# Weighting the expert results before they are stored, and adding the two choices on TensorE

### Which function is being tuned?

```python
def _L1_ffn_ref(x, Wg, Wu, Wd, Wr):
    flat = x.reshape(bsz * seq_len, dim)
    router_probs = jax.nn.softmax(flat @ Wr, axis=-1)
    topk_vals, topk_idx = jax.lax.top_k(router_probs, TOP_K)
    topk_vals = topk_vals / jnp.sum(topk_vals, axis=-1, keepdims=True)
    combine = jnp.sum(jax.nn.one_hot(topk_idx, N_EXPERTS, dtype=flat.dtype) * topk_vals[..., None], axis=1)
    output = jnp.zeros_like(flat)
    for e in range(N_EXPERTS):
        gated = jax.nn.silu(flat @ Wg[e]) * (flat @ Wu[e])
        output = output + combine[:, e:e + 1] * (gated @ Wd[e])
    return output.reshape(bsz, seq_len, dim)
...
x = x + _layernorm(_L1_ffn_ref(_layernorm(x, axis=-1), L1_ffn_Wg, L1_ffn_Wu, L1_ffn_Wd, L1_ffn_Wr), axis=-1)
```

### What was edited?

The two weights of a token are computed earlier and stored as two more columns of x3row_dram, so that each gather brings them with the row. In the expert part VectorE picks, with two small instructions per tile, the weight that belongs to each slot, and multiplies by it in the instruction that takes the product out of PSUM. The scatter's places are computed anew so that the 4 rows that one partition loads for a group lie together in y_dram. The last stage's loads are all issued at once, one of 512 KB per group, into the space of the expert weights; TensorE adds the two choices by two matmuls with the identity into one of two PSUM banks; VectorE takes the statistics from PSUM and multiplies by the factor and adds to X in one instruction; GpSimd computes the shift, and ScalarE adds it. The loops of this stage are unrolled.

```diff
@@ -96,8 +96,8 @@
 
         x1row_dram = nc.dram_tensor("x1row_dram", [T * P, ROWS], F32, kind="Internal").ap()
         sum_dram = nc.dram_tensor("sum_dram", [T * P, D], F32, kind="Internal").ap()
-        x3row_dram = nc.dram_tensor("x3row_dram", [T * P, D], F32, kind="Internal").ap()
-        y_dram = nc.dram_tensor("y_dram", [2 * T * P + NT * P, D], F32, kind="Internal").ap()
+        x3row_dram = nc.dram_tensor("x3row_dram", [T * P, D + 2], F32, kind="Internal").ap()
+        y_dram = nc.dram_tensor("y_dram", [2 * T * P + NT * P + W, D], F32, kind="Internal").ap()
 
         CON = ("wa", "wxp", "wdt", "bdt", "alog", "wout", "dp", "ident", "wg0")
         LATER = ("blk", "tri", "bits", "low_bit", "pcol", "tile128", "emask", "wqkv", "gamma", "wo", "wr",
...
@@ -246,7 +245,12 @@
         off = sb("off", [P, 4, E1])
         offi = sb("offi", [P, E1], I32)
         top = sb("top", [P, 2, T])
-        wts = sb("wts", [P, 2, T])
+        wts = sb("wts", [P, T, 2])
+        wrow = sb("wrow", [P, 4])
+        is_of = sb("is_of", [P, 2, NT])
+        sidx0 = sb("sidx0", [P, NT], I32)
+        place_bits = sb("place_bits", [P, 2, NT], I32)
+        ysum = wgu[:].rearrange("p n (c w) -> p n c w", c=2)
         slot = sb("slot", [P, 2, T])
         sloti = sb("sloti", [P, 2, 2, T], I32)
         ftile = sb("ftile", [1, NT, E1])
...
@@ -497,11 +502,13 @@
             for s in range(GR + lag):
                 step(lambda d: Group(0, s + d) if 0 <= s + d < GR else None)
 
+        SCORES = 16 * 2 * NB
+        g_y = [(s_x[c], 16 * NB) for c in range(CH)] + [(a_rowst, 16 * NB * CH), (a_scst, SCORES * CH),
+                                                        (d_acc[0], 16 * CH), (d_acc[1], 16 * CH)]
         block = ctx.enter_context(nc.Block())
         x_d = inp["x"].rearrange("(b c j p) d -> c p b j d", b=NB, c=CH, j=J, p=P)
         row_d = x1row_dram.rearrange("(b c j p) d -> c b p j d", b=NB, c=CH, j=J, p=P)
         sum_d = sum_dram.rearrange("(b c j p) d -> c p b j d", b=NB, c=CH, j=J, p=P)
-        SCORES = 16 * 2 * NB
         Xv = X[:, :, :, :].rearrange("p b c (j d) -> p c b j d", j=J)
 
         @block.sync
...
@@ -549,7 +556,7 @@
                         sp.dma_start(wd, inp["wd"]).then_inc(s_w1, 16)
             groups(sp, load_sums, 0, 0, 2)
 
-            row3_d = x3row_dram.rearrange("(g j p) d -> g p j d", j=J, p=P)
+            row3_d = x3row_dram.rearrange("(g j p) d -> g p j d", j=J, p=P)[:, :, :, 0:D]
 
             def store_rows(at):
                 g = at(0)
...
@@ -559,25 +566,27 @@
                                  row[:, g.b]).then_inc(q_rowst[g.b], 16)
             groups(sp, store_rows, 0, 0, 0)
 
+            sp.wait_ge(f_weights, LEAD + 2)
+            for u in range(2):
+                sp.wait_ge(q_rowst[u], LEAD + 16 * CH)
+            sp.dma_start(x3row_dram.rearrange("(t p) d -> p t d", p=P)[:, :, D:], wts[:]).then_inc(f_wst, 16)
+
             for q in range(4):
                 sp.wait_ge(f_st[q], 16 * ((NT - q + 3) // 4))
-            y_l = y_dram[0:2 * T * P, :].rearrange("(c g j p) d -> g p c j d", c=2, j=J, p=P)
+            y_l = y_dram[0:2 * T * P, :].rearrange("(c g p j) d -> g p c (j d)", c=2, j=J, p=P)
             out_l = outs[0].rearrange("(g j p) d -> g p j d", j=J, p=P)
             x_l = X[:].rearrange("p b c (j d) -> p (b c) j d", j=J)
 
-            def results(at):
-                g, l = at(2), at(-1)
-                if g:
-                    if not early(g, 2):
-                        sp.wait_ge(g_sum, LEAD + g.n - 1)
-                    for c in range(2):
-                        sp.dma_start(fin[:, g.b, c], y_l[ds(g.place, 1), :, c].rearrange("o p j d -> (o p) j d")).then_inc(
-                            g_y[g.b], 16)
-                if l:
-                    sp.wait_ge(g_out, LEAD + l.n + 1)
-                    sp.dma_start(out_l[ds(l.place, 1)].rearrange("o p j d -> (o p) j d"),
-                                 x_l[:, ds(l.place, 1)].rearrange("p o j d -> p (o j) d")).then_inc(s_out, 16)
-            groups(sp, results, 2, 1, 2)
+            def load_results(at):
+                g = at(0)
+                sp.dma_start(ysum[:, g.n], y_l[g.place]).then_inc(g_y[g.n][0], 16)
+            each_group(load_results, 0)
+
+            def store_results(at):
+                g = at(0)
+                sp.wait_ge(g_out, LEAD + g.n + 1)
+                sp.dma_start(out_l[g.place], x_l[:, g.place]).then_inc(s_out, 16)
+            each_group(store_results, 0)
             sp.wait_ge(s_out, LEAD + 16 * NB * CH)
 
         @block.gpsimd
...
@@ -671,18 +680,22 @@
             pool.wait_ge(r_lists, LEAD + 2)
             for u in range(2):
                 pool.wait_ge(q_rowst[u], LEAD + 16 * CH)
+            pool.wait_ge(f_wst, LEAD + 16)
 
             def route(at):
                 n = at(3)
                 if n:
                     if not early(n, 4):
                         pool.wait_ge(f_xtps, LEAD + n.n - 3)
+                        pool.wait_ge(f_wt, LEAD + n.n - 3)
                     nc.gpsimd.indirect_dma_start(xr[:, n.ring], None, x3row_dram,
                                                  bass.IndirectOffsetOnAxis(ap=gidx1[:, n.n:n.n + 1].bitcast(U32), axis=0)
                                                  ).then_inc(f_x[n.ring], 16)
                 o = at(-3)
                 if o:
                     pool.wait_ge(f_yr, LEAD + o.n + 1)
+                    if early(o, 1):
+                        pool.wait_ge(r_lists, LEAD + 3)
                     nc.gpsimd.indirect_dma_start(y_dram, bass.IndirectOffsetOnAxis(ap=sidx1[:, o.n:o.n + 1].bitcast(U32),
                                                                                    axis=0),
                                                  yr[:, o.ring], None).then_inc(f_st[o.ring], 16)
...
@@ -690,11 +703,14 @@
 
             def last_factor(at):
                 g = at(0)
-                if g:
-                    if not early(g, 2):
-                        pool.wait_ge(g_yn, LEAD + g.n - 1)
-                    power(g.b, g_var, g.n + 1, g_rstd)
-            groups(pool, last_factor, 0, 0, 2)
+                at_least(pool, g_x, g.n - 1)
+                power(g.b, g_var, g.n + 1, g_rstd)
+                pool.wait_ge(g_rstd, LEAD + g.n + 1)
+                at_least(pool, g_out, g.n - 1)
+                pc.mark(nc.gpsimd.tensor_tensor(nmr[:, g.b], mv[:, g.b, :, 0], rstd[:, g.b], ALU.mult))
+                pc.wait()
+                nc.gpsimd.tensor_tensor(nmr[:, g.b], shift2[:, g.place], nmr[:, g.b], ALU.subtract).then_inc(g_nmr, 1)
+            each_group(last_factor, 0)
 
         @block.scalar
         def _(act):
...
@@ -880,18 +896,17 @@
                                          ACT.Copy).then_inc(f_w, 1)
             pipeline(act, NT, move, 2, 0)
 
+            x_l = X[:].rearrange("p b c (j d) -> p (b c) j d", j=J)
+
             def finish(at):
-                n, m = at(1), at(0)
-                if n:
-                    act.wait_ge(g_y[n.b], LEAD + 32 * n.trip + 32)
-                    for j in range(J):
-                        last = nc.scalar.activation(fin[:, n.b, 0, j], fin[:, n.b, 0, j], ACT.Copy,
-                                                    scale=wts[:, 0, ds(J * n.place + j, 1)])
-                    last.then_inc(g_first, 1)
-                if m:
-                    act.wait_ge(g_nmr, LEAD + m.n + 1)
-                    normalise(lambda j: yn[:, m.b, j], lambda j: yn[:, m.b, j], m.b).then_inc(g_yn, 1)
-            groups(act, finish, 1, 0, 2)
+                g = at(0)
+                act.wait_ge(g_x, LEAD + g.n + 1)
+                act.wait_ge(g_nmr, LEAD + g.n + 1)
+                for j in range(J):
+                    last = nc.scalar.activation(x_l[:, g.place, j], x_l[:, g.place, j], ACT.Identity,
+                                                bias=nmr[:, g.b, j:j + 1])
+                last.then_inc(g_out, 1)
+            each_group(finish, 0)
 
         @block.vector
         def _(dve):
...
@@ -1290,6 +1305,11 @@
             nc.vector.tensor_tensor(top[:, 1], top[:, 1], top[:, 0], ALU.subtract).then_inc(r_choices, 1)
             nc.vector.tensor_copy(iota_tb[:], iota_t[:])
             nc.vector.tensor_copy(choice_b[:], choice128[:])
+            dve.wait_ge(f_weights, LEAD + 1)
+            w_of = wts[:].rearrange("p t c -> p c t")
+            do(nc.vector.tensor_scalar(w_of[:, 0], top[:, 1], 1.0, None, ALU.add))
+            do(nc.vector.reciprocal(w_of[:, 0], w_of[:, 0]))
+            nc.vector.tensor_tensor(w_of[:, 1], w_of[:, 0], top[:, 1], ALU.mult).then_inc(f_weights, 1)
 
             dve.wait_ge(r_counts, LEAD + 2)
             f2 = "p e t -> p (e t)"
...
@@ -1342,17 +1362,20 @@
             do(nc.vector.tensor_tensor(sif[:], slot_pad[:], sif[:], ALU.subtract))
             do(nc.vector.tensor_tensor(sif[:], sif[:], bank[3][:, NT:2 * NT], ALU.add))
```

(90 more changed lines are left out.)

### What does the profiler show before the change?

How to read it: one execution, slowest core, us unless ns; L and a number is a source line. 1 busy time by engine, 2 the same in 40 slices (tenths; PEclk the granted TensorE clock), 3 DMA queues, 4 the chain that set the end, 5 groups by cost and what they waited for, 6 DMA issues and landing times.

```text
span 863.1 us, 13474 instructions
## 1 busy us (share of the span) xinstructions
PE 556.8 (65%) x3892; PEld 397.3 (46%) x3894; DVE 453.7 (53%) x1887; ACT 339.4 (39%) x710; POOL 306.3 (35%) x287
## 2 busy tenths in 40 slices
PE   2576731136758527787898873269888889889500
PEld 1344400024535313333344443259888888889500
DVE  2686638879922248885265565943222222222365
ACT  3656320012223214444355531145445554555354
POOL 2131240033677723230011110036565556555222
PEclk9667565559897858788799995579999999999855
DMA  6000048011222340000000000001111111111253
GB/s 156 0 25 26 27 124 341 0 30 20 39 38 42 38 152 25 23 4 1 1 13 25 26 17 20 0 22 41 40 40 39 37 40 43 36 40 37 71 148 95
DMA packets 49368, 41.94 MB, mean 49 GB/s; under 512 B 11089, under 2 KB 45514, under 8 KB 48810
## 3 DMA queue, kind: packets, MB, share of 16 engines
q1 hardware_dynamic: 37626, 25.37, 9.4%
q0 software_dynamic: 10816, 15.74, 8.1%
q10 hardware_dynamic: 880, 0.27, 0.2%
HBM read 25.97 MB, written 15.27 MB: 48 GB/s over the span
## 4 chain that ended last, share of the span: by engine, by line
PE 41%; DVE 23%; issue 17%; ACT 6%; POOL 6%; DMA 3%; another core or an unknown queue 3%; ACTq 1%; SPq 0%; DVEq 0%; POOLq 0%
PE bank L1710 11%; PE bank L1719 7%; POOL rstd L651 3%; DVE arena L1098 2%; POOL sum_dram L639 2%; PE bank L1500 2%; DVE st L1137 1%; PE bank L1608 1%; PE bank L1536 1%; PE bank L1413 1%; ACT xnf L731 1%; DVE arena L1361 1%; DMA arena<-x1row_dram,idx 1%; PE bank L1412 1%
## 5 line engine op out<-in xcount | busy, mean ns | idle before, releaser
L1710 PE MATMUL bank<-arena 128*128 128x128 f32 x1136 | 144.5, 279 | 7.9 <-issue 7.6
L1710 PEld LDWEIGHTS bank<-arena 128*128 128x128 f32 x1136 | 136.4, 195 | 10.6 <-issue 10.2
L651 POOL TENSOR_TENSOR rstd<-ve,mhalf 128x4 f32<-128x4 f32 x40 | 52.1, 1303 | 215.2 <-DVE ve L1145 178.9
L1361 DVE TENSOR_TENSOR arena<-arena,bank 128x512 f32<-128x512 f32 x71 | 48.9, 688 | 142.6 <-issue 41.2
L686 POOL DMA_INDIRECT y_dram<-arena,sidx x71 | 70.0, 986 | 81.7 <-DVE arena L1366 69.8
L879 ACT ACTIVATE arena<-wgu 128x1024 f32 x71 | 75.1, 1057 | 51.7 <-PE bank L1710 35.2
L680 POOL DMA_INDIRECT arena<-x3row_dram,gidx x71 | 68.7, 968 | 65.3 <-DVE gidx L1346 43.9
L1719 PE MATMUL bank<-w,arena 128*128 x568 | 79.1, 283 | 14.5 <-DVE arena L1361 14.5
L1719 PEld LDWEIGHTS bank<-w,arena 128*128 128x128 f32 x568 | 70.6, 195 | 18.3 <-issue 18.2
L639 POOL DMA_INDIRECT sum_dram<-arena,idx x32 | 50.9, 1591 | 28.9 <-DVE arena L1124 22.2
L627 POOL DMA_INDIRECT arena<-x1row_dram,idx x32 | 31.1, 971 | 69.0 <-DVE idx L1106 59.9
(11 more groups left out here) (291 smaller groups left out, 1065.4 us busy)
## 6 DMA issues: line engine op xcount, KB each, us to landing
wgu<-in_wgu SPq DMA_DIRECT2D x1, 4096.0 KB, 12.7
xnf<-y_dram SPq DMA_DIRECT2D x16, 256.0 KB, 3.2
X<-in_x SPq DMA_DIRECT2D x8, 256.0 KB, 5.5
x1row_dram<-row SPq DMA_DIRECT2D x8, 256.0 KB, 2.4
sum_dram<-zero POOLq DMA_DIRECT2D x8, 256.0 KB, 5.4
w<-in_w SPq DMA_DIRECT2D x1, 2048.0 KB, 17.2
acc<-sum_dram SPq DMA_DIRECT2D x8, 256.0 KB, 2.9
w<-in_wd SPq DMA_DIRECT2D x1, 2048.0 KB, 9.9
```

Of the source, the lines that this page charges most:

```text
L651: nc.gpsimd.tensor_tensor(rstd[:, u], ve[:, u], mhalf[:, 0:J], ALU.pow).then_inc(done, 1)
L1361: nc.vector.tensor_tensor(gl[:, m.pair], sgl[:, m.pair], bank[3 + m.pair][:], ALU.mult).then_inc(f_gated, 1)
L1710: last = nc.tensor.matmul(bank[first + m.pair][:, h * P:(h + 1) * P], wnow[:, m.pair, at_:at_ + P], xrT[:, m.ring], start=True, stop=True)
```

### How fast was the old version?

| | |
|---|---|
| time, median of 3 | 873.57 us (869.72 to 876.02) |
| profiled execution | 864.88 us, span of the trace 863.1 us |
| granted TensorE clock, mean of the profiled execution | 0.806 |
| busy, share of the span | PE 65%, DVE 53%, ACT 39%, POOL 35% |
| 71 expert tiles | about 575 to 813 us of the span |
| last stage (loads of results to the end) | 813.5 to 863.1 us |

### What was predicted before the run?

TensorE was taken to set the expert part's pace, unchanged, and a chain, not bandwidth, the last stage. Six ring periods cost 3 us more, the ends return about 2: +1 us, 874.5 us, range 864 to 883 us.

### Did it help?

The kernel now needs 1.3% more time.

The changed kernel takes 881.92 us (median of 21 runs, 875.08 to 888.53), the kernel before 869.72 us in the 21 runs beside it. The ratio is 1.013 with a 95% interval of 1.0099 to 1.0161: slower by 11.3 us by the ratio, 12.2 us by the medians. The profiled execution took 883.55 us with a span of 881.8 us, against 864.88 and 863.1 us of before.

A forecast was written before the change was run, and what follows sets the result against it.

The forecast's parts named there:

- within 1%: Whole kernel: time within 1% of the kernel before, the likeliest outcome, chance 0.65.
- slower by over 1%: Whole kernel: more than 1% slower than the kernel before, chance 0.18.
- a ring of two PSUM banks in the last stage: Last stage: update frees a bank, TensorE fills it, statistics, next update; 5.6 us a period against 5.1 us a group before.
- The turn of the ring: Last stage: one period, 4.7 us at the high and 6.4 us at the low clock level, taken as 5.6 us.
- The two ends of the stage: Last stage: about 2 us come back at both ends, by earlier loads and the shift computed beside the update.
- the added VectorE work of a tile fits into its idle time: Expert part: two small VectorE instructions a tile, 0.4 us, 28 us in all, fit into idle time; no difference expected.
- slower case: Clock stays at 0.50 in the last stage (+8 us), added VectorE work shows 0.05 us a tile (+4): 885 us.

### Why the forecast's range held and one of its steps failed

The forecast was 874.5 us in a range of 864 to 883 us, with "within 1%" as the likeliest outcome (0.65). The measured 881.92 us lie in the range, near its upper end, and the ratio of 1.013 is slower by over 1%, to which the forecast gave 0.18. That the time lies in the range is in part luck: the forecast started from 873.57 us for the kernel before, the median of 3 executions, and 21 executions gave 869.72 us. The range reached 9.4 us above its own starting point; the change cost 11.3 us by the ratio, 12.2 us by the medians.

The cost has two parts. In the 71 expert tiles TensorE waits longer for VectorE's product, as two small VectorE instructions were added to each tile: with the change in place but the last stage of before, the kernel took 7.6 us more than before (4.3 to 10.9 us). In the last stage the adding of the two choices on TensorE runs in a ring of two PSUM banks, which is 3.8 us longer than the old chain (53.9 against 50.1 us); the ratios leave about 4 us for it too (1.30 less 0.87%).

**Foreseen: a ring of two PSUM banks in the last stage.** The forecast said that the separate loads, the weighting and the residual addition would leave the chain, but that update, fill by TensorE, statistics and next update would follow each other in one ring, 5.6 us a group against 5.1 us. The trace has 5.95 us: 1.12 us for the update, 2.45 to 3.65 us for the fill, 1.42 us for the statistics (844.61 to 846.03 us), the rest handovers. The last stage takes 53.9 us (52.7 in a second trace) against 50.1 us. With one bank for each of the 8 groups, and nothing else changed, the period was 2.46 us, the last stage 31.9 us, and the kernel 1.8% faster than before (850.18 us against 864.41). That shows that the ring, not the loads, set the stage, and that it ate the gain of the change. The Trainium skill, page "Perfetto Trace Analysis", section "Matmul Optimizations", says: "Ensure all 8 PSUM banks are being leveraged to maximize available instruction-level parallelism." The trace agrees: eight banks in place of two took 22 us off this stage.

**The turn of the ring was longer than forecast.** The forecast took a fill as 1.75 us at the high and 3.5 us at the low level of the clock, and a mean turn of 5.6 us. A fill measured 1.96 us at a granted clock of 1.00 and 3.75 us at 0.50. The granted clock averaged 0.66 in this stage, and of the six single fills four ran at 0.53 to 0.57 and took 3.27 to 3.65 us, one took 2.98 us at 0.63 and one 2.45 us at 0.76, 3.2 us on average. TensorE was busy for 26.01 of 53.8 us there, about half, and that did not bring the 2.4 GHz level for long. The turn of 5.95 us instead of 5.6 makes 2 us more over six turns. The two ends of the stage gave back 1.3 us where 2 us were forecast. So the stage came out 3.8 us longer, where the forecast's terms, 3 us for the turns less 2 us, made 1 us.

**The step that failed: "the added VectorE work of a tile fits into its idle time".** The forecast gave the expert part no change, since VectorE was busy for 65.73 of 238 us there; only its slower case had 0.05 us a tile, 4 us (its sum of 885 us leaves out the 2 us of the ends). The 7.6 us measured are 0.11 us a tile. Its busy time did grow by about the 28 us forecast (to 95.14 of 255 us), and VectorE is still idle for more than half of the time. Yet TensorE's waits for VectorE's product grew from 14.5 to 29.5 us, and the expert part from 243.1 to 254.6 us (249.5 in a second trace). With the expert part of the change and the last stage of before the kernel took 0.87% more than before (0.49 to 1.25%), with a last stage of 49.1 us: that is 7.6 us by the ratio, and none of it in the last stage. With the pair of small VectorE instructions taken out of the changed kernel, and the longer rows, the early weights and the new scatter left in, the expert part was back at 243.1 us and the kernel at 1.0067 of before, most of which is its last stage of 54.9 us. By the ratios the pair is worth 0.63%, 5.5 us. So the runs point to the pair as the part of the expert change that matters, and not to the longer rows of 520 bytes. TensorE waited for the gathers as little as before (6.1 against 6.0 us); what landed later in the changed kernel, 2.8 against 2.3 us, are the stores into x3row_dram ahead of the expert part.

**What was shown of the mechanism, and what was not.** Busy share was the wrong measure, since the pipeline's speed depends on a rhythm. In the slow pattern VectorE and ScalarE begin together, at 703.99 and 704.02 us, on products that TensorE had ended at about 700.8 us, and only when TensorE has also ended the next tile's products at 703.57; TensorE then stands for 1.25 us, and two tiles take 7.1 us. This happened before the change as well (19 of 69 pairs of tiles against 46), so the pair does not create it. It makes it more frequent, and by different amounts: the same expert code took 245.3 us (with eight banks in the last stage), 249.5 and 254.6 us (the changed kernel twice) and 254.0 us (with the last stage of before). A pair added to the kernel before cost only 0.4% (0.02 to 0.78%) and did not show in its trace, and a second pair in the changed kernel gave a time that is not clear of the changed kernel's (1.0125 against 1.0109 of before). So the cost is not proportional to VectorE's added time. The wait can be followed one step further. The signal of the first tile's up products came at 703.91 us, 3.1 us after their recorded end, and the signals of the five groups whose last matmuls started over 2.8 us came within 0.31 us. So the signals were late and came together; a wrong estimate of the matmuls' ends would not bunch them. Signals of two tiles within 1 us of each other were counted 13 times before, 10 times without the pair, 25 times in the changed kernel and 30 times with two pairs. Why the signals are held back, and why the pair makes this more frequent, stays open. VectorE's work and the waits that come with it were not tested apart. GpSimd's added wait for the pair shows once in the changed kernel's trace, for 3.4 us ahead of one gather.

One rival was not tested: the chip. The kernels without the pair, with eight banks, and before with a pair ran on one chip, where the expert part with the pair took 245.3 and 242.5 us and without it 243.1 us. The traces of 249.5, 254.0 and 259.1 us are from another chip. Of the changed kernel as it is no run is on record for the first chip (for its first 21 runs the chip is not recorded), so whether the chip, the rest of the kernel or chance sets how much the pair costs stays open.

**The sum.** The last stage with the ring was 1.8 to 4.8 us longer than before in four traces (51.9 to 54.9 against 50.1 us). The pair costs 5.5 to 7.6 us by the ratios, together 7 to 12 us; measured +11 to +12. The two halves taken alone add up to 0.67 + 0.87 = 1.5%, with the intervals covering 1.3%. The 3.4 us that the changed kernel's trace already lost before the change's first instruction belong to neither. They go with the clock: up to the first store into x3row_dram it was 0.742 to 0.746 in three traces whose first gather began at 569.5 to 570.5 us, and 0.733 to 0.710 in five that began at 573.3 to 580.8 us. The three are the kernels with the old last stage and the five those with the new one, so a tie to the change is not excluded; but the times leave no room for much of it, as the kernel without the pair has only 1 us outside its last stage.

### What carries over to other kernels?

When work moves from one engine's chain into a ring of PSUM banks, write down the ring (who frees the bank, who fills it, who must read it before the next one is freed) and add the durations: with statistics of the next group ahead of the update of this one, two banks put TensorE's fill in series with VectorE, 5.95 us a turn, where a bank per group left VectorE's 2.46 us. An engine that is busy for 28% of a tight pipeline is not thereby free for more small instructions: look at what its consumer waits for (here 14.5 us of TensorE's time before the change), and take that wait, not the idle share, as the sign that added work may cost. Where the same code differs by 9 us in one stage between two traces, compare many executions before reading a cause from one trace.

### What did the runs show of the hardware?

- Two consumers of one TensorE signal started 0.03 us apart (703.99 and 704.02 us), but some 3.2 us after the matmuls that they waited for had ended in the trace (about 700.8 us), and 0.4 us after TensorE had run out of work (703.57 us). The Trainium skill, page "Perfetto Trace Analysis", section "Tensor Engine Instruction (MATMUL, LD_WEIGHTS)", says that the profiler estimates a matmul's end. In this trace it was the signals: the signal itself is recorded at 703.91 us, and those of five groups of matmuls, whose last ones started between 700.50 and 703.29 us, came within 0.31 us.
- TensorE busy for about half of a 53.8 us stretch, in one piece of 6.7 us and six of 2.45 to 3.65 us, was granted 0.66 of full speed on average. The same fill of a PSUM bank (four records of 128x512) took 1.96 us at a granted clock of 1.00 and 3.75 us at 0.50.
- The 8 loads of 512 KB, issued within 4 us, landed 3.6 to 10.1 us after issue and moved 394 GB/s in the window from 831.5 to 838.2 us.
